# An expert stage whose sync queue issues token rows, stores and weights in that order, with the shared expert's weights prepared one stage earlier

## The chip, the cores and the metric

One core of a Trainium2 chip. The metric is the device time of one execution in microseconds. TensorE (PE) multiplies, VectorE (DVE), ScalarE (ACT) and GpSimd (POOL) work on tiles, and SyncE (SP) issues most transfers. Each engine works through its own list of instructions in order; semaphores tie the lists together.

## The reference

Two transformer layers on 32 sequences of 56 tokens of width 256 (1792 tokens). The change touches the mixture of experts of the first layer:

```
scores = sigmoid(x @ gate_w)                    # 32 experts in 4 groups
selected = top 6 of the experts in the 2 best groups
d = (silu(x @ w_gate[e]) * (x @ w_up[e])) @ w_down[e]      # for the chosen experts
expert_out = sum(d * weights)
shared = (silu(x @ sw_gate) * (x @ sw_up)) @ sw_down       # all tokens, hidden width 352
x = x + expert_out + shared
```

An expert has a hidden width of 176 (M); the shared expert has 352 and is treated as two halves, numbers 32 and 33 in the kernel before. Attention comes ahead of this, and a second layer behind it.

## The kernel before

The kernel runs phases one behind another, with a barrier between them: attention, mixing (`mix0_phase`), experts (`experts_phase`), then the second layer. Products are made to nearly f32 accuracy from f16 halves: a matrix scaled by 64 is split into a high half (ScalarE, a copy to f16) and a low half (VectorE, the rest), and three products are summed.

**Mixing** runs over 16 tiles of 112 tokens. In turn t, TensorE makes the scores of tile t-2, the output projection of tile t and the transpose of tile t-1. ScalarE does `score` (t-2), `high_rows` and `split_x` (t-1). VectorE does `normalise`, `split_x` (t-1) and `residual` (t), and in odd turns from 3 on `pick`, in even turns from 4 on `grow` and later `place_rows`, which choose experts and give each token its rows. SP loads oT of tile t+2 (line 1009, two buffers) and x of tile t+1, and stores finished rows. From turn 7 on GpSimd scatters token rows to the experts' places (line 1052); it begins the phase with constants (lines 1056 to 1074), which VectorE and TensorE wait for.

**Experts** runs over 88 tiles u of 256 rows (`NU`): 14 (`NSH`) for the shared expert, two per block of tokens, and 74 for routed rows. In the order of time a tile passes these steps: SP loads its rows transposed (`load_x`, line 1438, two buffers, ahead of which it waits for the products of tile u-2); TensorE makes gate and up products (`up`, 18 products); ScalarE the `gate_` (lines 1557, 1558); VectorE the `product` (1612, 1615); ScalarE the high half (`high`, 1566); GpSimd, in the shared tiles VectorE, the low half (1518, 1522); TensorE the down products (`down`, 10 products) of tile u-2 after `up` of tile u; VectorE the copy out of PSUM (`take`, 1634); SP the `store_y` (1445). The `blocks` loop writes out turns up to u = 35 (`LONG` is 36) and loops over the later ones.

Weights are loaded to one of three staging buffers by five transfers on SP's queue (`weights`, lines 1461 to 1465), split by ScalarE (`high_weights`, 1546 to 1550) and VectorE (`low_weights`, 1592 to 1599), and then stay on the chip. The order of all weights is `LINE`: the two shared halves (`FIRST`, loaded and split ahead of the first tile), then experts 0 to 31; `AT` gives the place in it. Experts 0 to 9 (`EARLY`) are split in the shared turns, expert 10 in turn 14, and so one a turn to expert 31 in turn 35 (`experts_at`). TensorE needs expert e only in turn e + 14. A load waits until VectorE has split what the staging buffer held, three places earlier in `LINE`.

On SP the four experts 10 to 13 (`AHEAD` is 4) are loaded ahead of the rows of tiles 14 and 15; then each turn u issues, in this order, the weights of turn u+4, the rows of tile u+2 and the store of tile u-2. In each turn ScalarE splits its expert ahead of gate and high half, VectorE ahead of product and copy (in the shared turns, behind the low half of the tile before).

At the head of the stage TensorE reads the packed words that say which expert each later tile belongs to (line 1695), and waits for the zeroed pads and eight low halves, that is both shared halves, before its first product.

Of the kernel before, what the change touches and what calls it, by code (L numbers as in the profile page):

```python
# [6 lines left out]
F16 = mybir.dt.float16  # L7
# [19 lines left out]
NE, NX, M = 32, 34, 176  # L27
# [899 lines left out]
def mix0_phase(nc, g, io):  # L927
# [3 lines left out]
    with phase(nc) as (ctx, a):  # L931
# [12 lines left out]
        xr = a.sb("m_xr", [TT, NT - LATE, 2 * H], F16)  # L944
        cur = a.sb("m_cur", [128, 2, 2, KC, TT], F16)
# [39 lines left out]
        g_in, gate = a.sem("m_g_in"), a.sem("m_gate")  # L985
        p_gate = a.sem("m_p_gate")
# [12 lines left out]
        @block.sync  # L999
        def _(sp):  # L1000
            sp.dma_start(gst[:], io.gate_w.rearrange("(c p) n -> p c n", p=128)).then_inc(g_in, 16)
            for n in range(4):
                sp.dma_start(wst[:, 4 * n:4 * n + 4],
                             io.Wo[512 * n:512 * n + 512, :].rearrange("(h p) n -> p h n", p=128)).then_inc(w_in[n], 16)

            def load_o(t):

                wait(sp, s["y_done"], t - 1)
                sp.dma_start(oT[:, t % 2].rearrange("p n h q -> p (n h q)"),
                             io.oT[ds(t, 1)].rearrange("a p n h q -> p (a n h q)")).then_inc(o_in[t % 2], 16)  # L1010

            def load_x(t):

                wait(sp, s["x_ready"], t - 1)
                sp.dma_start(xt[:, t % 2, :], io.x[ds(t * TT, TT), :]).then_inc(x_in[t % 2], 16)

            def keep(t):

                sp.wait_ge(s["row_lo"], t + 1)
                sp.dma_start(io.xd[ds(t * TT + NBX * BT, TT), :], rows_of(t)).then_inc(kept, 16)  # L1020
                sp.dma_start(io.xs[ds(t * TT, TT), :], xs[:, t, :]).then_inc(x_out, 16)

            for t in range(-2, NT + 1):
                if 0 <= t + 2 < NT:
                    load_o(t + 2)
                if 0 <= t + 1 < NT:
                    load_x(t + 1)
                if t >= 1:
                    keep(t - 1)
            sp.wait_ge(x_out, 16 * NT)  # L1030
            sp.wait_ge(kept, 16 * NT)

        @block.gpsimd
        def _(pool):
# [19 lines left out]

            made = Counted(pool, s["made"])
# [36 lines left out]
        @block.scalar  # L1092
        def _(act):
            act.wait_ge(g_in, 16)
            nc.scalar.activation(gw[:, 0], gst[:], ACT.Copy, scale=WS).then_inc(s["g_hi"], 1)
            for n in range(4):
                act.wait_ge(w_in[n], 16)
                part = slice(4 * n, 4 * n + 4)
                nc.scalar.activation(wo[:, 0, part], wst[:, part], ACT.Copy, scale=WS).then_inc(s["w_hi"], 1)

            def split_x(t):
                act.wait_ge(s["xT_done"], t + 1)
                nc.scalar.activation(cur[:, t % 2, 0], pX[:, 0:KC * TT].rearrange("p (c q) -> p c q", q=TT),
                                     ACT.Copy).then_inc(s["xT_hi"], 1)

            def high_rows(t):
                act.wait_ge(s["xn_ready"], t + 1)
                nc.scalar.activation(rows_of(t)[:, 0:H].rearrange("t (c p) -> t c p", c=KC),
                                     xn[:, t % 2].rearrange("t (p c) -> t c p", c=KC), ACT.Copy)\
                    .then_inc(s["row_hi"], 1)  # L1110

            def score(t):
                act.wait_ge(s["lg_done"], t + 1)
                nc.scalar.activation(sc[:, t], pL[0:TT, 0:NE], ACT.Exp, scale=-1.0 / WS).then_inc(s["scored"], 1)

            for t in range(NT + 2):
                if 0 <= t - 2:
                    score(t - 2)
                if 0 <= t - 1 < NT:
                    high_rows(t - 1)  # L1120
                    split_x(t - 1)

        @block.vector
        def _(dve):
# [122 lines left out]

            dve.wait_ge(s["made"], 11 + PACK)
            for t in range(NT + 5):
# [23 lines left out]
            own(nc.vector.tensor_tensor(g.comb[:], sc[:], sm[:].unsqueeze(2).to_broadcast([TT, NT, NE]), ALU.mult))  # L1273
            dve.wait_ge(s["turned"], 1)
# [75 lines left out]
def experts_phase(nc, g, io):  # L1350
# [7 lines left out]
    AHEAD = 4  # L1358
    LONG = NSH + NE - EARLY
    FIRST = [NE, NE + 1]  # L1360
    LINE = FIRST + list(range(NE))
    AT = {e: n for n, e in enumerate(LINE)}
    SENDS = [(t, k) for t in range(NT - LATE, NT) for k in range(TOPK)]
    with phase(nc) as (ctx, a):
# [50 lines left out]

        def columns(e, n, part, c):
            return g.wg[:, ds(e, 1), n, part, c] if part < 2 else g.wt[:, ds(e, 1), n, c]

# [3 lines left out]
        def experts_at(u):  # L1422
# [3 lines left out]
            if u == -1:  # L1426
                return FIRST
# [21 lines left out]
        def _(sp):  # L1449
            def weights(e):  # L1450
                n = AT[e]
# [3 lines left out]
                if e < NE:  # L1455
                    srcs = [t[e] for t in (io.w_gate, io.w_up, io.w_down)]
                else:
                    part = slice((e - NE) * M, (e - NE) * M + M)
                    srcs = [io.sw_gate[:, part], io.sw_up[:, part], io.sw_down[part, :]]
# [22 lines left out]
            def turn(tile):  # L1482
# [4 lines left out]
                for e in experts_at(u + AHEAD):  # L1487
                    weights(e)
# [50 lines left out]
        def _(act):  # L1539
            act.wait_ge(s["cleared"], 1)  # L1540

            def high_weights(e):
                n = AT[e]
# [24 lines left out]
            def turn(tile):  # L1568
                for e in experts_at(tile[0]):
                    high_weights(e)  # L1570
# [3 lines left out]
                u = tile[0]  # L1574
# [10 lines left out]
        def _(dve):  # L1585
            hits = Counted(dve, s["hits"])

            def low_weights(e):
                n = AT[e]
# [48 lines left out]
            def turn(tile):  # L1638
# [3 lines left out]
                for e in experts_at(u):  # L1642
                    low_weights(e)
                if exists(tile, NU):
                    product(tile)
                if exists(later(tile, -LAG), NU):
                    take(later(tile, -LAG))
                if isinstance(u, int) and 2 <= u < 2 + TOPK:
                    weigh(u - 2)
# [4 lines left out]
        def _(pe):  # L1654
# [13 lines left out]
            def down_part(out, k, e, cols, first, final):  # L1668
                three_products(nc, out, hh[:, k, 0, cols], hl[:, k, cols], g.wd[:, ds(e, 1), 0, 0],
                               g.wd[:, ds(e, 1), 1, 0], start=first, stop=False)  # L1670
                for n in range(2):
                    last = nc.tensor.matmul(out, hh[0:64 + MT, k, 1, cols], g.wd[0:64 + MT, ds(e, 1), n, 1],
# [24 lines left out]
            pe.wait_ge(s["zeroed"], 2)  # L1697
            pe.wait_ge(s["w_lo"], 8)
# [955 lines left out]
def build(nc, io):  # L2654
    with ExitStack() as ctx:
# [17 lines left out]
        with ExitStack() as inner:  # L2673
# [5 lines left out]
            g.xr = b.sb("xr", [TT, LATE, 2 * H], F16)  # L2679
            mix0_phase(nc, g, io)  # L2680
            g.wg = b.sb("wg", [128, NX, 2, 2, KC, 128], F16)
            g.wt = b.sb("wt", [128, NX, 2, KC, 64 + MT], F16)
            g.wd = b.sb("wd", [128, NX, 2, 2, H], F16)
# [42 lines left out]
```

## Time and profile before

| | us |
|---|---|
| three runs, median (lowest, highest) | 4492.59 (4489.01, 4495.38) |
| the profiled execution | 4492.47 |
| its span, first to last instruction | 4490.7 |
| mixing stage, first instruction to the last of VectorE | 2468.3 to 2631.3 |
| expert stage, first instruction to the last store | 2638.5 to 3062 |

Times in the rows are from the start of the span. A row in order of time has the start, the length, the engine, the line and what is written from what; in brackets stands how long the engine was idle before it and what ended that. SPq is the queue of SP: the length is what the issue takes, not the transfer. The granted clock of TensorE (PEclk) is a share of full speed: 0.50 is its lower level, 1.2 GHz, and 1.00 the upper, 2.4 GHz.

### The profile page before, as it was taken

Reading aid. Unit: us, or ns where it says so; the run is one execution under the profiler, and the core shown is the slowest. Engines: PE = TensorE matmul, PEld = TensorE weight load, DVE = VectorE, ACT = ScalarE, POOL = GpSimd, SP = SyncE. Lnnn points to the kernel's source line nnn. Section 1 sums busy time; section 2 is a strip of 40 time slices with the busy share of each in tenths; the row PEclk is TensorE's granted clock in tenths of the full one; section 3 lists DMA queues with packets and bytes.
Section 4 is the critical chain, followed back from the end, with each engine's and each line's share of the span. In section 5 each row is a group of like instructions: output and inputs, shape, how many; then the busy total and the mean of one; then the engine's idle time right before and its main releaser. Section 6 shows DMA issues by size and latency. Waiting matters only on the chain. (4 is left out here: it accounts for less than half of the span.)

```text
span 4490.7 us, 102139 instructions
## 1 busy us (share of the span) xinstructions
PE 3834.4 (85%) x34585; PEld 2951.4 (66%) x34585; DVE 3503.0 (78%) x5623; ACT 2425.1 (54%) x4102; POOL 2746.5 (61%) x2138
## 2 busy tenths in 40 slices
PE   5659999999999999999998745693299999999945
PEld 3427777767777777777777734582167777777734
DVE  4558888878888887888886565546789999999957
ACT  5625555645555555555554123441168888888833
POOL 5667877767877777777772361246536565555532
PEclk9879999999999999999999977896599999999956
DMA  6258788868877787788774655664354445445410
GB/s 252 103 124 163 168 170 175 163 147 171 168 163 166 159 170 160 163 179 168 161 167 102 205 157 133 157 164 135 109 131 132 128 132 128 133 127 135 110 33 26
DMA packets 1234042, 655.42 MB, mean 146 GB/s; under 512 B 1087569, under 2 KB 1160401, under 8 KB 1228606
## 3 DMA queue, kind: packets, MB, share of 16 engines
q1 hardware_dynamic: 1216606, 604.77, 58.1%
q0 software_dynamic: 9216, 22.03, 1.6%
q10 hardware_dynamic: 7760, 22.55, 1.4%
q8 instruction: 282, 4.62, 0.4%
q14 instruction: 178, 1.46, 0.1%
HBM read 185.32 MB, written 142.34 MB: 73 GB/s over the span
## 5 line engine op out<-in xcount | busy, mean ns | idle before, releaser
L116 PE MATMUL a_pa<-a_pTh,a_ch 125*128 125x224 f16 x3072 | 798.1, 260 | 24.2 <-issue 12.5
L2124 POOL TENSOR_TENSOR b_pTl<-b_pe,b_pTh 125x1344 f16<-125x1344 f32 x192 | 538.9, 2807 | 427.0 <-ACT b_pTh L2183 393.9
L118 PE MATMUL a_pa<-a_pTh,a_cl 125*128 125x224 f16 x3072 | 797.4, 260 | 0.0
L117 PE MATMUL a_pa<-a_pTl,a_ch 125*128 125x224 f16 x3072 | 797.3, 260 | 0.0
L707 ACT ACTIVATE a_pr<-a_pr,a_nmax 112x1500 f32<-112x1500 f32 x256 | 395.0, 1543 | 561.5 <-DVE a_nmax L786 561.5
L835 POOL TENSOR_TENSOR a_ksq<-a_kb 125x512 f32<-125x512 f32 x384 | 433.7, 1129 | 279.0 <-DVE a_kb L768 203.4
L852 POOL TENSOR_TENSOR a_kb<-a_kb,a_rk 125x512 f32<-125x512 f32 x384 | 513.4, 1337 | 68.5 <-POOL a_rk L846 34.2
L786 DVE CUSTOM_DVE_ANT_0 a_pr<-a_ps,a_mask 112x1500 f32<-112x1500 f32 x256 | 439.5, 1717 | 128.5 <-PE a_ps L118 128.3
L800 DVE SCALAR_TENSOR_TENSOR a_pl<-a_pr,a_inv,a_ph 112x1500 f16<-112x1500 f32 x256 | 507.5, 1983 | 13.5 <-ACT a_ph L714 11.6
L2229 DVE TENSOR_REDUCE b_mx<-b_ps 112x3 f32<-112x1500 f32 x256 | 438.4, 1713 | 51.4 <-PE b_ps L2306 50.8
L2176 ACT ACTIVATE b_pe<-b_pt 125x448 f32<-125x448 f32 x768 | 393.8, 542 | 109.3 <-PE b_pt L2328 104.0
L714 ACT ACTIVATE a_ph<-a_pr,a_inv 112x1500 f16<-112x1500 f32 x256 | 394.7, 1542 | 53.6 <-DVE a_inv L795 51.3
L697 ACT ACTIVATE a_kTh<-a_pw 128x500 f16<-128x500 f32 x384 | 221.1, 583 | 265.9 <-PE a_pw L878 261.6
L846 POOL TENSOR_TENSOR a_rk<-a_rk,mhalf 125x8 f32<-125x8 f32 x192 | 321.6, 1675 | 35.5 <-POOL a_rk L842 35.5
L2183 ACT ACTIVATE b_pTh<-b_pe 125x1344 f16<-125x1344 f32 x256 | 337.1, 1317 | 6.1 <-PE b_po L2344 4.2
L116 PEld LDWEIGHTS a_pa<-a_pTh,a_ch 125*128 125x128 f16 x3072 | 300.7, 98 | 51.9 <-issue 29.9
L116 PE MATMUL a_pw<-a_wk,a_cT 128*128 128x512 f16 x768 | 296.1, 386 | 41.6 <-DMA a_cT<-a_cl 33.8
L768 DVE SCALAR_TENSOR_TENSOR a_kb<-a_pw,a_bk 125x512 f32<-125x512 f32 x384 | 262.6, 685 | 74.9 <-PE a_pw L118 70.0
L117 PEld LDWEIGHTS a_pa<-a_pTl,a_ch 125*128 125x128 f16 x3072 | 301.5, 98 | 26.8 <-issue 0.3
L118 PEld LDWEIGHTS a_pa<-a_pTh,a_cl 125*128 125x128 f16 x3072 | 300.8, 98 | 0.9
L774 DVE TENSOR_TENSOR a_kTl<-a_pw,a_kTh 128x500 f16<-128x500 f32 x384 | 256.3, 673 | 54.5 <-ACT a_kTh L697 52.2
L116 PE MATMUL a_ps<-a_kTh,a_qh 128*112 128x500 f16 x768 | 289.1, 376 | 9.0 <-DVE a_nmax L786 8.6
(399 smaller groups left out, 10897.5 us busy)
## 6 DMA issues: line engine op xcount, KB each, us to landing
b_ks<-b_kn SPq DMA_DIRECT2D x768, 93.8 KB, 2.2
scratch_cT<-a_cT SPq DMA_DIRECT2D x64, 768.0 KB, 4.2
b_cT<-scratch_cT SPq DMA_DIRECT2D x32, 1536.0 KB
a_ctx<-ctx SPq DMA_DIRECT2D x128, 360.0 KB
scratch_xd<-q_zero ACTq DMA_DIRECT2D x4, 4736.0 KB
scratch_yd<-e_y SPq DMA_DIRECT2D x74, 256.0 KB, 2.2
scratch_oT<-a_ot SPq DMA_DIRECT2D x16, 896.0 KB, 4.6
m_oT<-scratch_oT SPq DMA_DIRECT2D x16, 896.0 KB
```

Source lines behind the costliest of these rows:

```text
L116: nc.tensor.matmul(out, a_hi, b_hi, start=start, stop=False)
L117: nc.tensor.matmul(out, a_hi, b_lo, start=False, stop=False)
L118: return nc.tensor.matmul(out, a_lo, b_hi, start=False, stop=stop)
L707: nc.scalar.activation(pr[:, n % 2], pr[:, n % 2], ACT.Exp, scale=-1.0, bias=nmax[:, par, n:n + 1], accum_out=rsum[:, par, n:n + 1]).then_ ...
L714: nc.scalar.activation(ph[:, n % 2, :, 0:KP], pr[:, n % 2].rearrange("p (k c) -> p k c", c=KP), ACT.Copy, scale=inv[:, par, n:n + 1]).then ...
L786: nc.vector.tensor_tensor_reduce(out=pr[:, n % 2].rearrange("p (a k) -> p a k", k=500), in0=ps_s[0:RP, :, 0:500], in1=mask[:].rearrange("p ...
L800: nc.vector.scalar_tensor_tensor(pl[:, n % 2, :, 0:KP], pr[:, n % 2].rearrange("p (k c) -> p k c", c=KP), inv[:, par, n:n + 1], ph[:, n % ...
L835: nc.gpsimd.tensor_tensor(ksq[:, n % 4], kb[0:KP, n % KBN], kb[0:KP, n % KBN], ALU.mult).then_inc(s["k_squared"], 1)
L852: nc.gpsimd.tensor_tensor(k4, k4, rk[:, 1, NKV * t:NKV * t + NKV].unsqueeze(2) .to_broadcast([KP, NKV, HD]), ALU.mult).then_inc(s["k_norme ...
L2124: nc.gpsimd.tensor_tensor(pTl[:, n % 2, :, 0:RP], pe_[:, n % NP], pTh[:, n % 2, :, 0:RP], ALU.subtract).then_inc(s["l_pool"], 1)
L2176: nc.scalar.activation(pe_[:, r % NP, 4 * third:4 * third + 4], ps_t[at % 2][0:KP, 0:4 * RP].rearrange("p (k c) -> p k c", c=RP), ACT.Exp) ...
L2229: nc.vector.tensor_reduce(mx[:, par, n], ps_s[0:RP, :, 0:500], AX.X, ALU.max).then_inc(s["max_ready"], 1)
```

## The change

Four edits that belong together.

1. The shared expert's two halves leave the list of weights. They get staging buffers and final buffers of their own (`shg`, `shd`; `g.sg`, `g.st`, `g.sd`), are loaded by SP in turn 1 of the mixing stage, split by ScalarE in turn 3 and by VectorE in turns 4 and 6. GpSimd zeroes the pads at the head of that stage.
2. In the expert stage SP issues in each turn the rows, the store and then the weights, and the weights are loaded two turns ahead of their split (`AHEAD` is 2).
3. In turns from 14 on ScalarE splits its expert behind gate and high half, and VectorE behind product and copy; the shared turns keep their order.
4. TensorE's wait for zeroed pads moves from the head of the stage to the first routed tile; the wait for the shared halves goes.

```diff
 mix0_phase, SP
+            def shared_weights():
+                sp.wait_ge(sh_zero, 2)
+                for e in range(2):
+                    part = slice(e * M, e * M + M)
+                    for m, w in enumerate((io.sw_gate, io.sw_up)):
+                        sp.dma_start(shg[:, e, m], w[:, part].rearrange("(p c) m -> p c m", c=KC)).then_inc(sh_in, 16)
+                    sp.dma_start(shd[:, e, 0, :], io.sw_down[e * M:e * M + 128, :]).then_inc(sh_in, 16)
...
             for t in range(-2, NT + 1):
+                if t == 1:
+                    shared_weights()
                 if 0 <= t + 2 < NT:
                     load_o(t + 2)
 mix0_phase, GpSimd
+            nc.gpsimd.memset(shd[:], 0.0).then_inc(sh_zero, 1)
+            nc.gpsimd.memset(g.st[:, :, :, :, MT:64], 0.0).then_inc(sh_zero, 1)
             made = Counted(pool, s["made"])
 mix0_phase, ScalarE
+            def high_shared():
+                act.wait_ge(sh_in, 160)
+                for e in range(2):
+                    for m in range(2):
+                        nc.scalar.activation(g.sg[:, e, 0, m], shg[:, e, m, :, 0:128], ACT.Copy,
+                                             scale=WS).then_inc(sh_hi, 1)
+                        nc.scalar.activation(g.st[:, e, 0, :, 64 * m:64 * m + MT], shg[:, e, m, :, 128:M], ACT.Copy,
+                                             scale=WS).then_inc(sh_hi, 1)
+                    nc.scalar.activation(g.sd[:, e, 0], shd[:, e], ACT.Copy, scale=WS).then_inc(sh_hi, 1)
             for t in range(NT + 2):
+                if t == 3:
+                    high_shared()
                 if 0 <= t - 2:
                     score(t - 2)
 mix0_phase, VectorE
+            def low_shared(e):
+                dve.wait_ge(sh_hi, 5 * e + 5)
...
                 if t < NT:
                     residual(t)
+                if t in (4, 6):
+                    low_shared(t // 2 - 2)
 experts_phase
-    AHEAD = 4
+    AHEAD = 2
-    FIRST = [NE, NE + 1]
-    LINE = FIRST + list(range(NE))
-    AT = {e: n for n, e in enumerate(LINE)}
 experts_phase, SP
             load_x(sp, gate, (0, 0, 0))
+            load_x(sp, gate, (2, 0, 1))
             sp.wait_ge(s["zeroed"], 1)
-            for e in FIRST:
-                weights(e)
-            load_x(sp, gate, (2, 0, 1))
...
-                for e in experts_at(u + AHEAD):
-                    weights(e)
                 if exists(later(tile, 2), NU):
                     load_x(sp, gate, later(tile, 2))
                 behind = later(tile, -LAG)
                 if exists(behind, NU) and not (early and behind[0] < NSH):
                     store_y(sp, gate, behind)
+                for e in experts_at(u + AHEAD):
+                    weights(e)
 experts_phase, ScalarE (VectorE likewise, around product and take)
-                for e in experts_at(tile[0]):
-                    high_weights(e)
+                u = tile[0]
+                early = isinstance(u, int) and u < NSH
+                if early:
+                    for e in experts_at(u):
+                        high_weights(e)
                 if exists(tile, NU):
                     gate_(tile)
                     high(tile)
-                u = tile[0]
+                if not early:
+                    for e in experts_at(u):
+                        high_weights(e)
 experts_phase, TensorE
-            pe.wait_ge(s["zeroed"], 2)
-            pe.wait_ge(s["w_lo"], 8)
...
-                    pe.wait_ge(s["w_lo"], 4 * AT[t] + 4)
+                    if t == 0:
+                        pe.wait_ge(s["zeroed"], 2)
+                    pe.wait_ge(s["w_lo"], 4 * t + 4)
```

## Rows read from the trace of the kernel before

**Rows 1.** Busy time by stretch: start:end, length, engines' busy us, PEclk, DMA share, GB/s.
```profile
2740.00:2880.00 140.00, 79.47 (x539) 64.53 (x538) 70.30 (x130) 52.05 (x135) 29.70 (x38) 0.73 0.55 148
2880.00:2893.00 13.00, 11.62 (x108) 10.39 (x106) 11.43 (x23) 7.41 (x19) 4.55 (x7) 1.00 0.49 122
```
**Rows 2.** Who waited for whom, 2740 to 2880: total us, times, longest.
```profile
PE e_pab L116 <- issue: 60.5, 10, 9.6
```
**Rows 3.** The waits of SP's queue, 2740 to 2880.
```profile
SPq L1461 <- DVE wd L1599: 60.2, 10, 13.1
```
**Rows 4.** Instructions in order of time, 2762 to 2770, VectorE, SP and TensorE.
```profile
2762.07 0.68 DVE L1599 SCALAR_TENSOR_TENSOR wd<-d_std,wd 128x512 f16<-128x512 f32 x1
2762.78 0.35 SPq L1461 DMA_DIRECT2D d_stg<-L_ffn_w_gate  x1
...
2765.13 1.23 SPq L1438 DMA_TRANSPOSE e_xb<-scratch_xd  x1
...
2768.53 0.37 PE L116 MATMUL e_pab<-e_xb,wg 128*128 128x256 f16 x1 [6.46 <-issue]
...
2769.59 1.23 SPq L1438 DMA_TRANSPOSE e_xb<-scratch_xd  x1
```
**Rows 5.** In order of time, ScalarE: the gates of tiles 14, 33, 35 and 36.
```profile
2739.79 0.39 ACT L1557 ACTIVATE e_h<-e_pab 128x256 f32<-128x256 f32 x1 [11.18 <-PE e_pc L118]
...
2879.41 0.37 ACT L1557 ACTIVATE e_h<-e_pab 128x256 f32<-128x256 f32 x1
...
2888.00 0.36 ACT L1557 ACTIVATE e_h<-e_pab 128x256 f32<-128x256 f32 x1
2890.91 0.37 ACT L1557 ACTIVATE e_h<-e_pab 128x256 f32<-128x256 f32 x1
```
**Rows 6.** Busy time of 2763 to 2772; below, the tokens' transfers issued there.
```profile
2763.00:2772.00 9.00, 3.47 (x20) 2.75 (x21) 3.49 (x7) 2.01 (x5) 1.56 (x2) 0.62 0.79 217
...
DMA to landing us min/median/max: 3.1/3.2/3.3
```
**Rows 7.** Head of the expert stage in order of time; the landing of its first tokens.
```profile
2638.57 1.26 SPq L1438 DMA_TRANSPOSE e_xb<-scratch_xd  x1
2639.92 0.67 SPq L1461 DMA_DIRECT2D d_stg<-L_ffn_sw_gate  x1
L1695 PEldq FUSED_REGOPS  x11: 146/146/165, 2640.2 to 2643.2; - x11
2643.51 0.55 SPq L1461 DMA_DIRECT2D d_stg<-L_ffn_sw_gate  x1
2645.33 0.63 ACT L1546 ACTIVATE wg<-d_stg 128x512 f16<-128x512 f32 x1 [34.00 <-DMA d_std<-L_ffn_sw_down]
2651.77 0.37 PE L116 MATMUL e_pab<-e_xb,wg 128*128 128x256 f16 x1 [23.28 <-DVE wd L1599]
DMA to landing us min/median/max: 3.2/3.2/3.2
```
**Rows 8.** Entry to the routed tiles in order of time, SP and TensorE.
```profile
2721.34 0.42 SPq L1465 DMA_DIRECT2D d_std<-L_ffn_w_down  x1
...
2735.75 0.37 PE L116 MATMUL e_pab<-e_xb,wg 128*128 128x256 f16 x1 [13.40 <-issue]
```
**Rows 9.** Mixing stage in order of time; below, groups by line, 2740 to 2880.
```profile
2493.83 0.33 SPq L1009 DMA_DIRECT2D m_oT<-scratch_oT  x1
2507.71 0.36 ACT L1103 ACTIVATE m_cur<-m_pX 128x224 f16<-128x224 f32 x1 [2.76 <-PE m_pX L1300]
2523.11 0.39 DVE L1161 TENSOR_TENSOR m_cur<-m_pX,m_cur 128x224 f16<-128x224 f32 x1 [3.83 <-ACT m_cur L1103]
2539.78 0.39 DVE L1161 TENSOR_TENSOR m_cur<-m_pX,m_cur 128x224 f16<-128x224 f32 x1 [2.89 <-ACT m_cur L1103]
...
L1546 ACT ACTIVATE wg<-d_stg 128x512 f16<-128x512 f32 x19 | 11.6, 613 | 0.0
L1592 DVE SCALAR_TENSOR_TENSOR wg<-d_stg,wg 128x512 f16<-128x512 f32 x19 | 16.5, 867 | 13.6 <-ACT wg L1546 13.6
```

More of the change, by code:

```diff
@@ L985, in mix0_phase @@
         g_in, gate = a.sem("m_g_in"), a.sem("m_gate")
+        sh_in, sh_zero, sh_hi, sh_lo = (a.sem("m_sh_" + n) for n in ("in", "zero", "hi", "lo"))
         p_gate = a.sem("m_p_gate")
@@ L1246, in place_rows @@
                     .then_inc(s["listed"], 1)
+            def low_shared(e):
+                dve.wait_ge(sh_hi, 5 * e + 5)
+                for m in range(2):
+                    nc.vector.scalar_tensor_tensor(g.sg[:, e, 1, m], shg[:, e, m, :, 0:128], WS, g.sg[:, e, 0, m],
+                                                   ALU.mult, ALU.subtract).then_inc(sh_lo, 1)
+                    cols = slice(64 * m, 64 * m + MT)
+                    nc.vector.scalar_tensor_tensor(g.st[:, e, 1, :, cols], shg[:, e, m, :, 128:M], WS,
+                                                   g.st[:, e, 0, :, cols], ALU.mult, ALU.subtract).then_inc(sh_lo, 1)
+                nc.vector.scalar_tensor_tensor(g.sd[:, e, 1], shd[:, e], WS, g.sd[:, e, 0], ALU.mult,
+                                               ALU.subtract).then_inc(sh_lo, 1)
             dve.wait_ge(s["made"], 11 + PACK)
@@ L1414, in tail, with shared, down_rows @@
             return g.wt[:, e, n, :, 64 * u:64 * u + MT]
+        def shared(e):
+            return isinstance(e, int) and e >= NE
         def columns(e, n, part, c):
+            if shared(e):
+                return g.sg[:, e - NE, n, part, c] if part < 2 else g.st[:, e - NE, n, c]
             return g.wg[:, ds(e, 1), n, part, c] if part < 2 else g.wt[:, ds(e, 1), n, c]
+        def down_rows(e, n, part, rows):
+            return g.sd[0:rows, e - NE, n, part] if shared(e) else g.wd[0:rows, ds(e, 1), n, part]
         def staged(at):
@@ L1450, in weights @@
             def weights(e):
-                n = AT[e]
+                n = e
                 at = n % STG
                 wait(sp, s["w_lo"], 4 * (n - STG + 1))
[L1455 to L1459, printed above, removed]
+                srcs = [t[e] for t in (io.w_gate, io.w_up, io.w_down)]
                 for m in range(2):
@@ L1641, in turn @@
                     low(u - 1)
-                for e in experts_at(u):
-                    low_weights(e)
+                early = isinstance(u, int) and u < NSH
+                if early:
+                    for e in experts_at(u):
+                        low_weights(e)
                 if exists(tile, NU):
@@ L1647, in turn @@
                     take(later(tile, -LAG))
+                if not early:
+                    for e in experts_at(u):
+                        low_weights(e)
                 if isinstance(u, int) and 2 <= u < 2 + TOPK:
@@ L1668, in down_part @@
             def down_part(out, k, e, cols, first, final):
-                three_products(nc, out, hh[:, k, 0, cols], hl[:, k, cols], g.wd[:, ds(e, 1), 0, 0],
-                               g.wd[:, ds(e, 1), 1, 0], start=first, stop=False)
+                three_products(nc, out, hh[:, k, 0, cols], hl[:, k, cols], down_rows(e, 0, 0, 128),
+                               down_rows(e, 1, 0, 128), start=first, stop=False)
                 for n in range(2):
-                    last = nc.tensor.matmul(out, hh[0:64 + MT, k, 1, cols], g.wd[0:64 + MT, ds(e, 1), n, 1],
+                    last = nc.tensor.matmul(out, hh[0:64 + MT, k, 1, cols], down_rows(e, n, 1, 64 + MT),
                                             start=False, stop=(final and n == 1))
@@ L2679, in build @@
             g.xr = b.sb("xr", [TT, LATE, 2 * H], F16)
+            g.sg = b.sb("sg", [128, 2, 2, 2, KC, 128], F16)
+            g.st = b.sb("st", [128, 2, 2, KC, 64 + MT], F16)
+            g.sd = b.sb("sd", [128, 2, 2, 2, H], F16)
             mix0_phase(nc, g, io)
-            g.wg = b.sb("wg", [128, NX, 2, 2, KC, 128], F16)
-            g.wt = b.sb("wt", [128, NX, 2, KC, 64 + MT], F16)
-            g.wd = b.sb("wd", [128, NX, 2, 2, H], F16)
+            g.wg = b.sb("wg", [128, NE, 2, 2, KC, 128], F16)
+            g.wt = b.sb("wt", [128, NE, 2, KC, 64 + MT], F16)
+            g.wd = b.sb("wd", [128, NE, 2, 2, H], F16)
             experts_phase(nc, g, io)
```

13 lines of the change are left out of this document (8 added, 5 removed).

## The prediction

> **What bounds the kernel now.** The kernel runs its phases one behind the other, with a barrier between them, so a change in the mixing and the expert stage is worth what it does to the length of these two. I first cut the span into stretches, then asked inside the expert stage who waits for whom, and last followed two turns in order of time.
>
> From 2740 to 2880 us TensorE is busy 79 of 140 us at a granted clock of 0.73, VectorE 70 and ScalarE 52: no engine is full. From 2880 to 2893, where experts are still split but none is loaded, the clock is 1.00 [rows 1]. In the first stretch TensorE stands idle 60.5 us in 10 gaps that no engine's result ends [rows 2], and SP waits 60.2 us in 10 pieces for VectorE's last weight split, ahead of a weight load [rows 3]. Ten each: the same event. In order of time [rows 4]: the split at line 1599 begins at 2762.07, SP may then issue the five loads of an expert (from 2762.78 to 2765.1), and only behind them the transpose of tokens (2765.13). TensorE starts at 2768.53, when these have landed. The loads that the tokens stand behind are needed four turns later, the tokens at once. So this part is bound by **the order of SP's queue**: split of tile u+1, loads, tokens of tile u+2, products, gate, split of u+3, a ring of two turns. From the gate of tile 14 to that of tile 36 it takes 2739.79 to 2890.91, 151.1 us for 22 turns; the two turns between 2879.41 and 2888.00, with splits but no loads, take 4.30 us each [rows 5].
>
> **The change part by part.** The sum is made against the profiled execution's own 4492.47 us (span 4490.7), which is the median of the runs (4492.59) within 0.1 us.
>
> *Turns 14 to 35.* SP now issues tokens, store, weights. Tokens of u+2 wait for the products of u only; the store of u-2 waits for VectorE's copy of that tile; the loads wait for a split that VectorE made a turn earlier, so the 60.2 us of [rows 3] go. What is late next? Two things close together. (1) SP's own issue time: where it already runs without a stop, one turn of tokens, store and loads takes 2765.13 to 2769.59, 4.46 us, a little of it perhaps waiting [rows 4]; I take 4.42. (2) The ring ScalarE high half, VectorE split, VectorE product, ScalarE high half: 4.30 us [rows 5]. The moved splits (behind gate and high on ScalarE, behind product and take on VectorE) do not shorten this ring, since the next tile's product still stands behind this tile's split; TensorE needs the split ten turns later, so nobody else waits. 22 turns at 4.42 are 97.2 us: **-53.9**. The bounds are 4.30 (-56.5) and 5.3 (-34.5; see the first rival).
>
> The loads now lie two turns ahead of their split instead of four. After the tokens of a tile are issued, the loads are all issued 4.4 us later and land 1.8 us after that by the first group of five (last issue over at 2643.51, ScalarE starts at 2645.33) [rows 7]; ScalarE wants them 3.2 + 2.0 + 1.9 = 7.1 us after the tokens (landing [rows 6]; 18 of a turn's 28 products, whose 3.9 us at a mean clock of 0.73 [rows 1] are 2.9 at full clock; gate and high half, an estimate from the ring). 6.2 against 7.1 is tight, but a load late by a microsecond delays a split and no item of SP's queue. There the store is the item that could wait: VectorE's copy is over 3.2 + 2.0 + 2.2 = 7.4 us after the tokens of its turn are issued (landing, products, gate to copy as half the ring), and the store comes two SP turns and one transpose after them, 8.8 + 1.3 = 10.1. I cost both at nothing; if the cover is gone, 4.30 plus the lateness is the turn. Behind a waiting store stand the loads and the next tile's tokens, and behind those TensorE.
>
> Is there room for the transfers? Where SP already issues at this pace the sixteen DMA engines are busy 0.79, and the tokens land in 3.1 to 3.3 us [rows 6]. The Trainium skill, DMA: Bandwidth & Descriptors, section "Latency and other measured facts", gives HBM's access latency as 0.2 us on average and 2 us at high load. By that rule tokens and loads would land some 2 us later, and the first rival's turn would be the likely one; the rows at 0.79 do not show it.
>
> *Entry to tile 14.* TensorE stops for 13.40 us before 2735.75 [rows 8]: the tokens of tile 14 stand behind four experts' loads, the last of which waits for the split of turn 14. With two experts ahead, the last load is that of expert 11, whose place in the old queue is the one that ends with the issue at 2721.34 [rows 8]; tokens follow at 2721.85 and land 3.3 us later, 2725.2: **-10.5**, bounded by the whole gap (-13.4) and by a landing of 5 us (-8.8). The later issue for tiles 15 and 16 finds TensorE at work.
>
> *Start of the stage.* The first product waits 23.28 us, to 2651.77, for the split of the second shared half [rows 7]. Both halves are now split before. What is late next: the first tokens, issued at 2638.57 and landed 3.2 us later (2641.8), and TensorE's reading of the expert words, whose eleven register steps end after 2643.2 [rows 7]. I take 2643.6: **-8.2**; bounds -9.9 (tokens alone) and -5.7 (the words and 2.5 us for what else the gap covered). The tokens of tile 2 and the first expert's loads keep their order and move along, and ScalarE's and VectorE's eight weight operations are gone from here.
>
> *Mixing stage.* SP issues ten strided loads before it loads oT of tile 3; five took 2639.92 to 2643.51, so 7.2 us [rows 7]. SP has two short loads a turn of 6.9 us, so it is free some 5 us ahead of 2493.83, and oT of tile 3 is issued 2.0 us later than that, at 2495.8 [rows 9]; TensorE wants it about 2502, a product's length ahead of the split at 2507.71. ScalarE gets ten operations: 2 x (2 x 0.31 + 2 x 0.27 + 0.61) = 3.6 us, at half, a quarter and all of line 1546 [rows 9]. They lie behind its split of tile 1 and ahead of that of tile 2 at 2507.71, which it reached with 2.76 us to spare after two short operations that fit as well [rows 9]. VectorE gets 2 x (2 x 0.44 + 2 x 0.25 + 0.7) = 4.2 us by line 1592, 2.1 in each of turns 4 and 6; it idles 3.83 and 2.89 us in these turns before it can split x [rows 9]. GpSimd's two memsets, some 1.2 us, lie ahead of constants that nobody reads for 8 us. New waits: ScalarE for loads that land five microseconds before it comes, VectorE for ScalarE turns after it is done. In all **+0.5**, with 0 and +9.8 as bounds (2.0 + 3.6 + 4.2, nothing hidden); it cannot go below zero, as work is only added.
>
> The sum: -53.9 - 10.5 - 8.2 + 0.5 = -72.1, so 4492.5 - 72.1 = **4420**.
>
> **The rivals.**
> (A) *The transfers bind, or loads come late.* The same bytes pass in 4.4 us instead of 6.9, 0.55 becomes 0.86 of the DMA engines [rows 1]; tokens and loads land late and a turn takes 5.3 us (4.30 and one microsecond of waiting). Against it: 0.79 with landings of 3.2 us [rows 6]. -34.5 instead of -53.9: 4440.
> (B) *The mixing stage isn't covered*: the loop there is a ring of five engines, and each small delay could count. +9.8 instead of +0.5: 4430.
> (C) *TensorE stays at the lower level.* It would idle over 1 us a turn; TensorE's 79.47 busy us in 140 are 3.9 us a turn of 6.9 at a mean of 0.73, so 5.7 at 0.50 [rows 1]. 22 x 5.7 = 125 us, -26 in place of -53.9: 4448. Against it: clock 1.00 between 2880 and 2893 at turns of 4.3 us [rows 1].
> (D) *Slower than before.* The loads hang behind the store, the store behind the copy of u-2, and the split of u+2 behind the loads: a ring over three turns, 7.3 us (2.35 of loads [rows 4], 4.30 of the ring [rows 5], some 0.6 of the store) plus the loads' landing. It sets the turn once the landing exceeds 3 x 4.42 - 7.3 = 6.0 us; it eats the whole gain of 72 us at turns of 7.7 us, that is a landing of 15.8 us, and makes the kernel slower by over 0.2% at 17.2 us. Price there: 4502. Landings of 1.8 and 3.2 us speak against it [rows 6, 7].
> (E) *The order isn't what made TensorE wait*: the ring of splits would hold a turn at 7 us by itself, and only start and entry gain: 4474. Against it: the 4.30 us turns of [rows 5] hold all the splits.
>
> **How the numbers follow.** Chances: forecast 0.74, A 0.10, B 0.06, C 0.04, D 0.03, E 0.03. The forecast's own bounds: low 4420 - 2.6 - 2.9 - 1.7 = 4413; high, with the milder ends, 4428. To leave out no more than 2 in 10 the range reaches to A and takes in B: 4413 to 4440. About 0.2% (9 us) is what a measurement of this kernel can tell from no change; faster 0.96 (all but D and the rest), within 0.01, slower 0.03.
>
> **What would show it.** Right: first product near 2643.6; gap before tile 14 near 3 us; gates of tiles 14 to 36 some 4.4 us apart, SP without waits of several microseconds for line 1599, and a clock near 1.00 there; the mixing stage of its old length. Wrong: gates 5 us apart with ScalarE waiting for loads (A), a longer mixing stage (B), matmuls of 0.42 us all through the turns (C). The prediction falls if SP, in its new order, meets a wait that the old order hid, above all the store's for VectorE's copy.

## The result, and the profile after

| | before | after |
|---|---|---|
| median of four runs each, us (lowest, highest) | 4493.77 (4489.01, 4495.38) | 4428.19 (4425.01, 4432.75) |
| profiled execution, us | 4492.47 | 4425.01 |
| mixing stage, first SP issue to the expert stage's first GpSimd instruction | 170.19 | 173.46 |
| expert stage's start to the gate of tile 0 | 17.14 | 10.28 |
| gate of tile 0 to that of 13 | 68.72 | 68.98 |
| gate of tile 13 to that of 14 | 15.42 | 6.30 |
| gate of tile 14 to that of 36 | 151.12 | 99.83 |

The ratio is 0.9857, 95% interval 0.9839 to 0.9874: 65.6 us less, inside the range of 4413 to 4440 and 8 us above the forecast of 4420. The profiled executions differ by 67.5 us: -6.9 at the start, -9.1 at the entry, -51.3 in the turns, +3.3 in the mixing stage, and -3.5 in all the rest (2.8 of it ahead of the mixing stage). The last two cancel by chance, as the runs below show for the first of them.

Busy time of the turns between 2735 and 2820 in the changed kernel (start:end, length, busy us of PE, PEld, DVE, ACT and POOL, granted clock, DMA share, GB/s) answers to [rows 1]:

```profile
2735.00:2775.00 40.00, 28.98 (x238) 24.09 (x236) 35.01 (x67) 24.99 (x66) 14.87 (x19) 0.96 0.88 237
2775.00:2820.00 45.00, 31.30 (x274) 26.73 (x274) 37.80 (x71) 27.22 (x69) 15.78 (x20) 1.00 0.93 246
```

The clock is up from 0.73 to 0.96 and 1.00, the share of the DMA engines from 0.55 to 0.88 and 0.93, and VectorE is busy 84 to 88% instead of 50%. The waits of SP's queue between 2716 and 2826 (us in all, times, longest) answer to [rows 3]:

```profile
SPq L111 <- PE e_pc L118: 7.2, 2, 6.0
SPq L1504 <- DVE wd L1645: 2.5, 1, 2.5
SPq L111 <- DVE e_y L1680: 1.5, 1, 1.5
```

The wait for VectorE's last split is 2.5 us instead of 60.2; the longest one left, 6.0 us for TensorE, is the entry's. In order of time, the places that answer to [rows 4, 5, 7, 8]: first product and gate of the stage, entry, gates of tiles 14, 15 and 36, and two of SP's turns:

```profile
2643.90 0.39 PE L116 MATMUL e_pab<-e_xb,sg 128*128 128x256 f16 x1 [14.94 <-issue]
2648.01 1.28 ACT L1598 ACT_TABLE_LOAD   x1 [36.22 <-PE e_pc L118]
2649.30 0.38 ACT L1598 ACTIVATE e_h<-e_pab 128x256 f32<-128x256 f32 x1
...
2715.26 0.42 SPq L1508 DMA_DIRECT2D d_std<-L_ffn_w_down  x1
2715.81 1.23 SPq L1485 DMA_TRANSPOSE e_xb<-scratch_xd  x1
2720.82 0.37 PE L116 MATMUL e_pab<-e_xb,wg 128*128 128x256 f16 x1 [4.56 <-DMA e_xb<-scratch_xd]
2724.58 0.39 ACT L1598 ACTIVATE e_h<-e_pab 128x256 f32<-128x256 f32 x1 [3.44 <-PE e_pc L118]
2728.80 0.63 ACT L1607 ACTIVATE e_hh<-e_h 128x512 f16<-128x512 f32 x1 [3.44 <-PE e_pd L1723]
2730.72 0.36 ACT L1598 ACTIVATE e_h<-e_pab 128x256 f32<-128x256 f32 x1
...
2799.93 1.88 SPq L1485 DMA_TRANSPOSE e_xb<-scratch_xd  x1
2805.25 1.25 SPq L1485 DMA_TRANSPOSE e_xb<-scratch_xd  x1
2809.72 1.23 SPq L1485 DMA_TRANSPOSE e_xb<-scratch_xd  x1
...
2824.41 0.38 ACT L1598 ACTIVATE e_h<-e_pab 128x256 f32<-128x256 f32 x1 [1.19 <-PE e_pc L118]
```

Three things differ from the plan. First, ScalarE loads its table for Silu behind the wait for TensorE, 1.28 us in the path; in the kernel before the load ran ahead of that wait:

```profile
2650.89 1.28 ACT L1557 ACT_TABLE_LOAD   x1
...
2655.65 0.38 ACT L1557 ACTIVATE e_h<-e_pab 128x256 f32<-128x256 f32 x1 [3.47 <-PE e_pc L118]
```

Second, the gap at the entry is 4.56 us, and tile 15 follows tile 14 only after 6.14 us, because ScalarE's high half (2728.80) waits 3.44 us for a down product. Third, the later turns are 4.47 us where SP issues without a stop (2805.25 to 2809.72), but 5.32 where a transpose's issue is long (2799.93 to 2805.25). The 22 turns are one of 6.14, then about 4.31 each between the gates of tiles 16 and 25, and 4.60 each between those of 26 and 36.

### The profile page after: what moved, and what is told of

Read it like the earlier page. It is cut to its first block and busy times, and to the rows that moved or that the text cites. A ratio compares the mean times of both kernels' runs of the same rounds, so it can differ in the third digit from the quotient of the medians.

```text
span 4423.3 us, 102146 instructions
## 1 busy us (share of the span) xinstructions
PE 3821.0 (86%) x34585; PEld 2944.5 (67%) x34585; DVE 3506.6 (79%) x5625; ACT 2425.2 (55%) x4104; POOL 2748.3 (62%) x2140
## 5 line engine op out<-in xcount | busy, mean ns | idle before, releaser
L2280 DVE TENSOR_REDUCE b_mx<-b_ps 112x3 f32<-112x1500 f32 x256 | 438.9, 1714 | 51.3 <-PE b_ps L2357 50.8
```

What stands on the lines that cost most here:

```text
L2280: nc.vector.tensor_reduce(mx[:, par, n], ps_s[0:RP, :, 0:500], AX.X, ALU.max).then_inc(s["max_ready"], 1)
```

## Experiments

**Which edit carries what.** The first kernel has SP's new order and the shorter distance of the loads (two tiles ahead instead of four), and nothing else of the change; the second has the shared expert's move alone.

```diff
 e1: kernel before
-    AHEAD = 4
+    AHEAD = 2
-                for e in experts_at(u + AHEAD):
-                    weights(e)
                 if exists(later(tile, 2), NU):
                     load_x(sp, gate, later(tile, 2))
...
                     store_y(sp, gate, behind)
+                for e in experts_at(u + AHEAD):
+                    weights(e)
 e2: changed kernel, with the order of issue, AHEAD and the place of the splits as before
```

> The kernel before with only SyncE's order in its expert stage changed (rows of two tiles on, store, weights, and weights two tiles ahead instead of four); the shared expert stays at the stage's head and the splits stay ahead of the gate. Theory (the order is the cause of the old turn): turns 14 to 35 fall from 6.87 us to 4.4 to 4.6 us, so their 151.1 us become about 100, the step from the gate of tile 13 to that of 14 falls from 15.4 to 6 to 7 us, and the whole is 60 to 62 us below the kernel before, near 4432. Rival 1 (the order needs the shared expert out of the way or the splits behind the gate): the turns stay above 5.5 us and less than 30 us is gained. On the mixing stage: this kernel has the mixing stage of before. If the 3.3 us that the changed kernel spends more there come from the change, this one takes about 170.2 us with two turns at a granted clock of 0.81; if they are chance, two, three or four such turns can show here as well.

> The changed kernel with the expert stage's old order (weights, rows, store, four tiles ahead, splits ahead of the gate); only the shared expert is still loaded and split in the mixing stage. Theory: the turns are back at 6.87 us (151 us for 22) and the old entry of 15 us; what stays is the earlier start, -8.2 by the forecast, -6.9 by the trace of the changed kernel since ScalarE's table load lies behind the wait, less the price of the mixing stage, 0.5 to 3.3 us: 4486 to 4491, ratio 0.998 to 0.9995. Rival 1: the shared expert in the way was what made the turns long, and more than 20 us is gained. Rival 2 (the mixing stage pays in full): the mixing stage takes 173.4 us or more with four turns at a granted clock of 0.81, and the whole is within 3 us of before.

Measured: order and distance 4436.61 us, ratio 0.987 (0.9855 to 0.9885), 56 us for the 60 to 62 expected; the move alone 4487.06 us, 0.9987 (0.9978 to 0.9996), 5.6 us. In the traces order and distance give 103.6 us for the 22 turns and 6.13 from gate 13 to gate 14; the move alone leaves 149.0 and 15.49. The waits of SP's queue with the move alone, 2731 to 2871, are those of [rows 3]:

```profile
SPq L1504 <- DVE wd L1640: 60.5, 10, 13.1
```

So order and distance together are the cause; they need neither the move nor the later splits. Which of the two removes the 60 us is not shown: no run has the old order with two tiles ahead, or the new one with four. Either could: a load two tiles ahead waits for a split that was made a turn earlier, and tokens that are issued first do not stand behind their own turn's loads.

**What the mixing stage pays.** The second kernel has the new mixing stage and the first the old one, so these two also test the +3.3 us. Whole stage and two of its turns, first of the changed kernel, then of the order and distance alone, then of the move alone (start:end, length, TensorE's busy us, granted clock, DMA share, GB/s):

```profile
2465.56:2639.02 173.46, 113.26 (x937) 0.81 0.54 176
2519.72:2527.77 8.05, 6.41 (x57) 1.00 0.56 172
2544.48:2553.45 8.97, 8.10 (x60) 0.81 0.61 211
```
```profile
2464.32:2637.70 173.38, 113.36 (x937) 0.81 0.52 169
2518.67:2526.39 7.72, 6.41 (x57) 1.00 0.53 171
2543.10:2550.40 7.30, 6.43 (x60) 1.00 0.72 247
```
```profile
2467.80:2638.36 170.56, 109.88 (x937) 0.83 0.55 179
2544.48:2553.45 8.97, 8.10 (x60) 0.81 0.61 211
...
2563.61:2570.91 7.30, 6.43 (x60) 1.00 0.70 245
```

The old stage took 170.19 us once and 173.38 once, the new one 173.46 and 170.56. What differs is the number of turns in which the granted clock is 0.81, part of the turn at the lower level, and 60 products take 8.1 us of TensorE's time instead of 6.4: two of them give the short stage, four the long. Over all thirteen traces of this study the old code shows 2 and 4 such turns, the new code 2 (five times), 3 (once) and 4 (five times), in differing places. As the old code shows both lengths and the new one too, the 3.3 us cannot be laid on the edit. What the edit does cost is one turn of 8.05 to 8.07 us, in each of eleven traces, against 7.70 and 7.72: the turn behind VectorE's first five splits (those ran from 2514.53 to 2516.22, the turn from 2519.72). What in that turn grew was not followed up. At equal numbers of such turns the whole stage is 0.1 to 0.9 us longer.

**The place of the splits, and the distance of the loads.**

```diff
 e3, in ScalarE's turn (VectorE's likewise, with low_weights)
-                early = isinstance(u, int) and u < NSH
-                if early:
-                    for e in experts_at(u):
-                        high_weights(e)
+                for e in experts_at(u):
+                    high_weights(e)
                 if exists(tile, NU):
                     gate_(tile)
                     high(tile)
-                if not early:
-                    for e in experts_at(u):
-                        high_weights(e)
 e4
-    AHEAD = 2
+    AHEAD = 3
```

> The changed kernel with ScalarE's and VectorE's splits put back ahead of gate and product in every turn of the expert stage. Theory (the ring holds the same work in either order, and in the later turns SyncE's issue sets the pace): turns 14 to 36 stay at 4.5 us (99.8 us +- 2) and the time within 3 us of 4428. Rival: with the splits in front, gate and product wait for the loads (landing 3.3 us behind the last issue), the turns take 4.9 us or more, and the time is 8 us or more longer, 4436 and up.

> The changed kernel with weights loaded three tiles ahead instead of two. Theory (SyncE's issue bounds the turn, and what is queued ahead of the tokens of tile 14 bounds the entry): the turns stay at 4.5 us, but expert 12's five loads now stand ahead of the tokens of tile 14 and wait for the split of expert 9 in turn 13, so the step from gate 13 to gate 14 grows from 6.3 to about 11 us: 4432 to 4433. Rival (loads come late): earlier loads bring all turns to the ring's 4.30 us, -5 us, and the whole is at or below 4428.

Measured: 4429.73 us (4426.62 to 4434.62) with the splits in front, which the runs cannot tell from 4428.19. The trace can: 22 turns take 103.2 us instead of 99.8, and between the gates of 16 and 25 a turn is 4.79 instead of 4.31. The waits of ScalarE and of SP's queue between 2733 and 2826 show why:

```profile
ACT e_hh L1607 <- DVE e_h L1656: 25.3, 20, 1.6
ACT wg L1587 <- DMA d_std<-L_ffn_w_down: 13.2, 15, 2.2
...
SPq L111 <- DVE e_y L1675: 9.6, 14, 4.0
```

ScalarE waits 13.2 us for loads; in the changed kernel that wait is 0.2 us. And SP waits 9.6 us in 14 pieces for VectorE's copy, where the changed kernel waits 1.5 us once. Together they close the ring that rival D of the prediction describes: the loads stand behind the store, the store waits for the copy, the copy stands behind the split, and the split waits for the loads. The kernel with order and distance alone, whose splits are in front too, has it as well (8.5 us in 12 pieces for the copy between 2716 and 2826). So the run's rival is there at less than half its price (+3.4 us in the turns): behind gate and high half the split no longer waits for the loads' landing, and behind the copy it no longer delays the store.

With three tiles ahead: 4437.10 us (4435.39 to 4439.06), above the 4432 to 4433 expected. The tokens of tile 14 are issued at 2721.80, behind expert 12's loads, TensorE's gap is 9.37 us, and the step from gate 13 to 14 is 11.38, as expected. The turns did not stay as expected either: 22 take 104.3 us, and between 2735 and 2835 SP waits 9.6 us in four pieces for VectorE's last split (longest 7.0). The wait of the old distance comes back in part. The kernel lost 9 us; in the traces 5 are at the entry and 4.5 in the turns.

**Is it SP's issue that sets the later turns?** One kernel adds a sixth, tiny load, one takes a load away; in these and the one that follows, ScalarE's wait counts the loads accordingly (not shown).

```diff
 e7, weights()
+                sp.dma_start(spare[:, at, :], srcs[2][128:M, 0:64]).then_inc(w_in[at], 16)
 e6, weights(), instead of the two loads of 48 rows, for all experts but the last
+                    rows = srcs[2][128:M]
+                    rows = bass.AP(rows.tensor, rows.offset, [[0, 2], [H, 64], [1, H]])
+                    sp.dma_start(std[:, at, 1, :], rows).then_inc(w_in[at], 16)
```

> The changed kernel with a sixth load an expert on SyncE's queue: 48 rows of 64 elements (12 KB) into a buffer that only ScalarE's wait for the loads looks at. Theory (SyncE's issue sets the turns): 0.47 us more in each turn, 4.46 + 0.47 = 4.93 us, so 22 turns take about 108 us, 8 to 9 us more, and the time is 4434 to 4438. Rival (ring, TensorE or bytes set them): 12 KB of some 1 MB a turn change nothing, within 2 us of 4428.

> The changed kernel with the two loads of w_down's last 48 rows put into one (it writes all 128 partitions, 33 KB more bytes for an expert; the last expert keeps two), so that SyncE issues four loads an expert instead of five. Theory (SyncE's issue sets the later turns): its turn falls from 4.46 by about 0.47 to 4.0 us, the ring of 4.30 us takes over in all turns, 22 turns take about 95 us instead of 99.8, and the time falls by 4 to 6 us to 4422 to 4424. Rival 1 (transfers set the turn): more bytes make turns 26 to 35 longer, 4.6 to 4.8 us. Rival 2 (TensorE or the ring sets them): no change within 1.5 us.

With the sixth load 4441.74 us (4431.32 to 4442.94), above the 4434 to 4438 expected: 22 turns take 109.4 us, 4.97 each, 0.43 more a turn, near the 0.47 expected, and the step from gate 13 to 14 grew as well (7.93 us). The stretches of the changed kernel above, here:

```profile
2735.00:2775.00 40.00, 26.88 (x207) 21.88 (x205) 31.89 (x60) 22.72 (x60) 13.46 (x18) 0.91 0.84 216
2775.00:2820.00 45.00, 29.70 (x260) 25.14 (x258) 34.41 (x66) 25.84 (x66) 13.64 (x18) 1.00 0.86 221
```

Every engine and the DMA engines are less busy than in the changed kernel, and the turn is longer by the issue of one load (0.47 us from one to the next): SP's queue is the bound here, not the transfers.

The merged load went the wrong way, to 4454.91 us (4451.67 to 4465.54), turns of 5.55 us. DMA engines' share in tenths and GB/s in 40 slices of 2775 to 2825, and one such slice looked at alone:

```profile
DMA  9916994199916991199916992199926999159911
GB/s 388 152 48 147 370 315 82 45 323 384 144 47 150 388 308 48 43 318 388 145 47 156 370 313 68 45 332 374 144 48 155 393 292 49 44 131 393 313 48 43
...
2777.25:2778.50 1.25, 1.05 (x10) 0.68 (x8) 1.22 (x4) 0.75 (x2) 0.00 (x0) 1.00 0.14 48
```

In each turn all engines run at up to 393 GB/s and then fall to 43 to 49 GB/s at a share of 0.14, about two engines of sixteen (0.125). SP's transposes behind it take 2.8 us to issue instead of 1.23 and land after 6.7 us. The Trainium skill, DMA: Bandwidth & Descriptors, section "Why a DMA increments its semaphore by 16 and not by 1", says that a transfer runs on the largest number of engines up to 16 that divides the slowest dimension (of a size other than one) of both its access patterns; here these are 128 partitions and 2, so two engines. The trace agrees (0.14 and 48 GB/s). The next kernel moves the same bytes with an outer dimension of 64:

```diff
 e6b, weights(), instead of all three loads of w_down, for all experts but the last
+                    for k in range(2):
+                        rows = srcs[2][64 * k:]
+                        rows = bass.AP(rows.tensor, rows.offset, [[H, 64], [(128 - 64 * k) * H, 2], [1, H]])
+                        sp.dma_start(std[64 * k:64 * k + 64, at], rows).then_inc(w_in[at], 16)
```

> The changed kernel with w_down loaded by two transfers of 64 partitions (each partition two rows of 1 KB, strides given by hand; the last expert keeps its three), so four loads an expert instead of five, and the same bytes as with the merged tail. Theory for the merged tail's 27 us loss: that one transfer, whose outer dimension was 2, ran on two of the 16 DMA engines (45 to 48 GB/s in the slices in which only it ran), and everything queued behind it waited; with an outer dimension of 64 this is gone. Then SyncE issues 0.47 us less a turn (about 4.0), the ring of 4.30 us bounds all turns, 22 turns take 95 us instead of 99.8, and the time is 4422 to 4425. Rival 1: the 33 KB more for an expert, or fewer and larger transfers, are what cost: the turns take 5.5 us again, 4450 and up. Rival 2: SyncE isn't the bound, and the turns stay at 4.54 us.

Measured: 4428.84 us (4423.93 to 4432.44), the 27 us are gone, so neither bytes nor size cost them. The 22 turns take 98.8 us instead of 99.8: ten of them 4.29 or 4.30 (the ring), a few 4.8 to 6.1. Two things ate the expected 5 us. A load of two rows a partition takes 0.64 us to issue, not 0.43, so SP's turn fell only from 4.42 to 4.32. And the DMA engines are now full:

```profile
2735.00:2775.00 40.00, 29.83 (x233) 24.73 (x231) 33.80 (x64) 24.48 (x66) 14.44 (x19) 0.91 0.96 249
2775.00:2820.00 45.00, 33.52 (x294) 28.51 (x293) 39.45 (x74) 28.39 (x75) 16.85 (x22) 1.00 0.98 255
```

Three limits thus lie close together in a turn of the changed kernel: the ring at 4.30 us, SP at 4.42, the transfers, by an estimate from their shares, at 3.8 to 4.3 (0.88 of 4.31, 0.93 of 4.60). Why the issue of one transpose in four to six takes 1.7 to 2.2 us was not tried, and stays open.

**Start and entry.**

```diff
 e5, ScalarE, ahead of its first wait for TensorE
+            nc.scalar.activation(hh[0:1, 1, 0, 0:1], hb[0:1, 1, 0, 0:1], ACT.Silu)
 e8, SP: expert 10, tokens of tile 14, expert 11, tokens of tile 15
-            for u in range(NSH, NSH + AHEAD):
-                for e in experts_at(u):
-                    weights(e)
+            weights(EARLY)
             sp.wait_ge(sent, 16 * len(SENDS))
-            for u in (NSH, NSH + 1):
-                load_x(sp, gate, (u, u % 2, u // 2))
+            load_x(sp, gate, (NSH, NSH % 2, NSH // 2))
+            weights(EARLY + 1)
+            load_x(sp, gate, (NSH + 1, (NSH + 1) % 2, (NSH + 1) // 2))
 e10: e8, and on TensorE
-                elif t == LAG - 1:
+                elif t == 0:
                     down_shared(NBS - 1)
```

> The changed kernel with one Silu of a single element on ScalarE ahead of its first wait for TensorE in the expert stage. Theory: the table load of 1.28 us moves ahead of the wait for up(0), the first gate follows its matmuls at once, and the gate of tile 0 comes 1.3 to 1.5 us earlier (8.8 to 9.0 us after the stage's start instead of 10.28); the time falls by 1 to 1.5 us, less than the runs' spread. Rival: the Copies of the splits that follow bring a second table load, so nothing is won or 1.3 us is lost.

> The changed kernel with the tokens of tile 14 issued ahead of expert 11's loads instead of behind them. Theory (the 4.56 us for which TensorE waits ahead of tile 14 are SyncE's queue: the tokens are issued at 2715.8 us, right behind expert 11's loads, which waited for a staging buffer): the wait falls to between 0 and 2 us, the step from gate 13 to gate 14 from 6.30 to 2.5 to 4.5 us, and the time by 2 to 4.5 us. Rival: the tokens wait for TensorE's tile 12 or for the scatters anyway, and nothing moves; or expert 11's loads, now later by the 1.3 us of a transpose's issue, come late for turn 15 and take it back.

> The changed kernel with the tokens of tile 14 ahead of expert 11's loads, and TensorE's last product of the shared expert's down projection ahead of the gate and up products of tile 15 instead of behind them. Theory: with the rows alone the step from gate 13 to gate 14 fell from 6.30 to 2.76 us, but gate 14 to gate 15 grew from 6.14 to 9.57, since ScalarE's next instruction waits for that product, and it stood behind tile 15, whose tokens can't be loaded before tile 13 is done. Ahead of tile 15 it fills TensorE's wait: gate 14 to 15 falls to about 6 us, and gate 13 to 16 from 16.8 (changed kernel) to 13 to 14 us; the time is 3 us below the changed kernel, 4424 to 4426. Rival: tile 15's tokens, not that product, hold the chain, and gate 14 to 15 stays above 9 us.

The early Silu: the gate of tile 0 comes 8.94 us after the stage's start instead of 10.28, the 1.34 expected. The runs do not resolve it (4432.16 us, 4421.46 to 4435.08).

Tokens first: 4425.04 us (4420.91 to 4426.29), TensorE's gap 1.82 us, gate 13 to 14 in 2.76 us. But gate 14 to 15 grew to 9.57, and from gate 13 to gate 36 the trace shows 108.1 us, against 106.1 in the changed kernel: the entry's gain was lost again at once, and the lower median is not explained by it. ScalarE's high half of tile 14 with the tokens first, and with the product moved too:

```profile
2718.95 0.63 ACT L1606 ACTIVATE e_hh<-e_h 128x512 f16<-128x512 f32 x1 [6.88 <-PE e_pd L1722]
```
```profile
2721.81 0.63 ACT L1606 ACTIVATE e_hh<-e_h 128x512 f16<-128x512 f32 x1 [3.90 <-PE e_pd L1722]
```

The wait falls to 3.90 us, not to nothing: TensorE gets there only when the low half of tile 13 is made (3.09 us of waiting ahead of that product). Gate 14 to 15 takes 7.15 us, where about 6 was expected, and gates 13 to 16 take 13.70 us instead of 16.83. The turns behind them took longer (101.8 us from gate 14 to gate 36), so that some 1.5 us of these 3.1 are left at gate 36. The kernel takes 4421.44 us (4420.11 to 4428.71).

**All of it.** Early Silu, tokens and product moved, w_down in two loads:

> All that the runs point to, in one kernel: the early Silu (-1.3 us), tokens of tile 14 ahead of expert 11's loads with the shared product ahead of tile 15 (-3 us), w_down in two transfers of 64 partitions (-5 us). By the theory 4417 to 4420, below both kernels; if the two transfers fail as the merged one did, 4445 and more.

4422.53 us (4415.47 to 4424.35), ratio to before 0.9843 (0.983 to 0.9857), above the 4417 to 4420 expected; of its parts, the two loads of w_down had shown no gain in the runs. Its longest run lies below the shortest of the changed kernel (4425.01), but the intervals of the two ratios overlap, so a further gain is likely and not shown. In its trace the way from the stage's start to the gate of tile 36 is 177.5 us against 185.4. The 7.9 us are 1.3 at the start, 1.5 between the gates of 0 and 13, 3.5 between those of 13 and 14 and 1.5 behind. The 1.5 between the gates of 0 and 13 need not be the edits': in the five kernels that have the same code there (the changed one, splits in front, three tiles ahead, tokens first, tokens and product) that stretch takes 66.0 to 69.3 us. The median of this last kernel cannot be told from that of the one with tokens and product alone.

## Why the prediction came out as it did

- **The bound.** Right: SP's queue held the turns, and its new order and distance alone gain 56 us. How much of it is the order's and how much the distance's stays open. Rival E falls, and so does the first run's rival, which wanted the shared expert out of the way or the splits behind the gate.
- **Turns, -53.9 forecast, -51.3 measured.** The step "22 turns at 4.42" was mis-sized: 99.8 us, not 97.2. SP's issue (4.42 to 4.47) and the ring (4.31) were read rightly, and each sets the pace in a part of the stage. The sum left out the first turn, 6.14 us (1.7 more), which hangs on a down product that stands behind tile 15, and the long transposes, which make the last ten 4.60 (1.8 more); the ring's turns gave 1.0 back.
- **"The moved splits do not shorten this ring."** This step missed what the move is worth: with the splits in front a turn between the gates of 16 and 25 is 4.79 us instead of 4.31, since ScalarE waits for loads and SP for VectorE's copy, the wait that the prediction named as the one to fear. It saw that the loads were tight (6.2 against 7.1 us), with a landing of 1.8 us behind the last issue, and costed them and the store at nothing. In that run the landing was 2.1 and 3.8 us in two turns (2769.89 to 2771.96 and 2759.33 to 2763.17), so nothing is the price for the new place of the splits only.
- **Entry, -10.5 forecast, -9.1 measured.** The term that was off is the landing: 3.3 us was taken, the tokens of tile 14 landed after 4.8. They left right behind expert 11's last load, as said. What made them late is not shown: with tokens first, ahead of expert 11's loads, they took 4.6, and with three tiles ahead 3.4. The bound with a landing of 5 us (-8.8) was the nearer.
- **Start, -8.2 forecast, -6.9 measured at the first gate.** Counted from the stage's start, the first product came after 4.9 us, where 5.1 was forecast. What was missed is one step on: the table load had been covered by the wait for the second half's split, and it now stands in the path (1.28 us).
- **Mixing, +0.5 forecast.** Right, 0.1 to 0.9, though the profiled execution shows +3.3; the third of a microsecond in the turn behind VectorE's first splits is a part that is not hidden.
- **Rivals.** A: loads are not late (0.2 us of waiting in 85 us) and tokens land in 3.1 to 4.1 us at shares of 0.88 and 0.93, where [rows 6] had 3.1 to 3.3 at 0.79. The 2 us more that the prediction weighed from the Trainium skill, DMA: Bandwidth & Descriptors, "Latency and other measured facts", do not show at these loads. B: the stage is covered but for a third of a microsecond in one turn. C: the clock is 0.96 and 1.00. D: in the changed kernel the store did not hold the loads back (1.5 us of waiting for VectorE's copy); with the splits in front its ring showed (9.6 us), at a price of 3.4 us.

With the mixing stage at 0.4 us (the move alone against before, 170.56 and 170.19, with two turns of lowered clock each) the sum of the parts, -6.9 - 9.1 - 51.3 + 0.4 = -66.9, stands against 65.6 between the medians.

## What to carry to other kernels

In a queue that works in order, issue first what the engines need next, and what is needed several turns later behind it, and issue that no earlier than its buffer is free, or all that follows waits with it; then look for the next limit in the rows before counting the gain, since here the ring and SP's issue lay 0.12 us a turn apart and the transfers close below them. The first turn behind a boundary has an order of its own and is to be costed by itself. When waiting work goes away, ask what else ran under that wait: here it was a table load.

## What the runs showed of the hardware

- A merged transfer with an outer dimension of 2 ran at 43 to 49 GB/s and held up all that was queued behind it, 27 us for 31 transfers; with an outer dimension of 64 and the same bytes, the 27 us were gone.
- SP's issue time depends on the pattern: 0.43 us for one row of 1 KB a partition, 0.64 for two.
- ScalarE's table load took 1.28 us in each kernel. In the two kernels in which ScalarE splits the shared halves at the stage's head, the load ran ahead of the wait for TensorE; in the nine in which the gate is the stage's first activation, it ran behind that wait; in the two with the early Silu it ran ahead again. The Trainium skill, ScalarE: Activation LUTs, section "What ACT_TABLE_LOAD costs", gives about 1283 ns for the load itself, and the trace agrees. In the changed kernel the gate followed the load at once (2648.01 to 2649.30).
- The number of turns of the mixing stage with a granted clock of 0.81 in the same code varied between two and four from one execution to the next, worth 3 us: a single pair of traces would have charged them to the edit.
